# Early-fusion block on eight cores: three kinds of norm applied by VectorE in one instruction instead of VectorE and ScalarE in two

**Trace summary.** The page is one execution under the profiler, slowest core; times in us unless marked ns, Lnnn a source line. Parts: engine busy times, 40 slices in busy tenths (PEclk is TensorE's granted clock), DMA queues, the critical chain, the costliest instruction groups (busy, mean ns, idle before and its releaser), DMA issues. The chain is left out here.

```text
span 112.3 us, 1884 instructions; the slowest of 8 cores (110.6 to 112.3 us)
## 1 busy us (share of the span) xinstructions
PE 94.0 (84%) x579; PEld 64.5 (57%) x579; DVE 80.8 (72%) x232; ACT 68.5 (61%) x189; POOL 47.4 (42%) x60
## 2 busy tenths in 40 slices
PE   0954999995879699899999998789999996977880
PEld 0313794562346338548566755447776775856770
DVE  2352553989899494967689887897598998959621
ACT  4286001756677989989999997979725247223200
POOL 6100003601946199493921806440426659272500
PEclk9996569999999999999999999999999999999998
DMA  1889999100000000000000000000000000010111
GB/s 20 243 216 288 287 309 298 66 13 14 2 0 6 3 0 0 6 0 0 0 0 6 0 0 0 3 0 6 0 0 6 0 0 0 0 41 0 41 47 41
DMA packets 4766, 5.51 MB, mean 49 GB/s; under 512 B 451, under 2 KB 4099, under 8 KB 4756
## 3 DMA queue, kind: packets, MB, share of 16 engines
q1 hardware_dynamic: 4756, 5.38, 17.1%
HBM read 4.85 MB, written 0.46 MB: 47 GB/s over the span
## 5 line engine op out<-in xcount | busy, mean ns | idle before, releaser
L408 POOL TENSOR_TENSOR wn<-wf,w_scale 128x512 f32<-128x512 f32 (+2 forms) x8 | 9.6, 1220 | 14.6 <-DVE wf L645 14.6
L1074 PE MATMUL bank<-idle 128*128 128x512 bf16 x45 | 13.4, 436 | 2.8 <-DVE idle L465 2.8
L403 POOL TENSOR_TENSOR wn<-wf,w_inv 128x512 f32<-128x512 f32 (+2 forms) x8 | 8.5, 1084 | 16.5 <-DVE w_inv L636 16.5
L1040 PE MATMUL bank<-wgu_hi,fx_hi 128*113 128x512 f32 (+1 forms) x24 | 9.5, 394 | 0.3 <-DVE fx_lo L746 0.2
L1074 PEld LDWEIGHTS bank<-idle 128*128 128x128 bf16 x45 | 4.8, 110 | 8.4 <-DVE idle L465 2.8
L1040 PE MATMUL bank_a<-wd_hi,fh_hi 128*113 128x256 f32 x24 | 7.1, 294 | 2.6 <-DVE fh_lo L791 2.0
L1040 PE MATMUL bank<-wgu_hi,fx_lo 128*113 128x512 f32 (+1 forms) x24 | 9.0, 376 | 0.0
L1040 PE MATMUL bank<-wgu_lo,fx_hi 128*113 128x512 f32 (+1 forms) x24 | 9.0, 375 | 0.0
L450 POOL TENSOR_TENSOR h_quot<-h_hid,hb_inv 113x704 f32<-113x704 f32 (+2 forms) x5 | 6.6, 1332 | 5.1 <-DVE hb_inv L773 3.7
L1141 PE MATMUL bank<-wqk_sb,x_t 128*113 128x512 f32 x16 | 7.7, 606 | 1.1 <-DVE rope_n L668 0.6
L457 POOL TENSOR_TENSOR h_deq<-h_code,hb_scale 113x704 f32<-113x704 f32 (+2 forms) x5 | 5.8, 1157 | 4.7 <-DVE h_code L785 2.5
(11 more groups left out here) (193 smaller groups left out, 271.7 us busy)
## 6 DMA issues: line engine op xcount, KB each, us to landing
wp_sb<-in_wp SPq DMA_DIRECT2D x2, 384.0 KB, 7.7
wf<-in_wgu SPq DMA_DIRECT2D x1, 768.0 KB, 11.5
wf<-in_wdown SPq DMA_DIRECT2D x1, 704.0 KB, 10.2
wf<-in_wgu SPq DMA_DIRECT2D x1, 640.0 KB, 9.9
wqk_sb<-in_wqk_t SPq DMA_DIRECT2D x1, 512.0 KB, 8.7
out<-res SPq DMA_DIRECT2D x4, 112.0 KB
px<-in_patches SPq DMA_DIRECT2D x2, 216.0 KB
hx<-in_txt SPq DMA_DIRECT2D x4, 77.0 KB
```

Source lines behind the costliest of these rows:

```text
L403: pool.tensor_tensor(blocks(wn[:, pieces[n]], BLK), blocks(wf[:, pieces[n]], BLK), spread(w_inv[:, piece_blocks(n)], BLK), ALU.mult).then_ ...
L408: pool.tensor_tensor(blocks(wn[:, pieces[n]], BLK), blocks(wf[:, pieces[n]], BLK), spread(w_scale[:, piece_blocks(n)], BLK), ALU.mult).the ...
L1040: last = pe.matmul(dst, a(k), w(k), start=(n == 0), stop=(n == len(passes) - 1))
L1074: pe.matmul(warm_ps, idle_16[:, 0:P], idle_16[:], start=True, stop=True)
```

**Old kernel.**

| what | value |
|---|---|
| time, median of 3 runs | 114.47 us (114.28 to 114.54) |
| the profiled execution's own time | 114.02 us |
| its span on the slowest core | 112.3 us (the cores lie from 110.6 to 112.3) |
| PE busy | 94.0 us (84%) |
| DVE (VectorE) busy | 80.8 us (72%), 232 instructions |
| ACT (ScalarE) busy | 68.5 us (61%), 189 instructions |
| POOL (GpSimd) busy | 47.4 us (42%), 60 instructions |

**Computes.**

```python
y = _layernorm(patches, ln1_g, ln1_b)                  # the patch norm, 768 columns
y = jnp.einsum('bnd,de->bne', y, Wp) + bp
h = _layernorm(y, ln2_g, ln2_b)
h = jnp.concatenate([h, txt], axis=1)                  # 36 + 77 = 113 tokens of 256 columns
h = h + attention(_layernorm(h))                       # 16 sub-heads of q and k, RMS norm, rotary, softmax, differential
h = h + feed_forward(_layernorm(h))                    # FP4 quantised weights and inputs, 256 -> 2 x 704 -> 256

def _layernorm(x, axis=-1, eps=1e-05):
    m = jnp.mean(x, axis=axis, keepdims=True)
    v = jnp.var(x, axis=axis, keepdims=True)
    return (x - m) / jnp.sqrt(v + eps)
```

**Patch.** VectorE now applies ten norms but one: for the four attention norms (`x_norm`), the four feed forward norms (`fx_norm`) and patch tile one of two (index 0, `patch_norm`) it runs one `tensor_scalar`, (x - mean) times root, in the place in its list where it formed the shift. The nine shifts and the nine ScalarE instructions fall away. The second patch tile (index 1) keeps its shift on VectorE and its `activation` on ScalarE. `patch_normed` becomes one semaphore for each tile, as two engines now write them.

```diff
-            def patch_bias(i):
-                dve.wait_ge(on.early_rooted, i + 1)
-                dve.tensor_scalar(px_bias[i][0:PR], px_mean[i][0:PR, 0:1], px_rstd[i][0:PR], -(1.0, math.sqrt(PD))[i], ALU.mult,
+            def patch_bias():
+                dve.wait_ge(on.early_rooted, 2)
+                dve.tensor_scalar(px_bias[1][0:PR], px_mean[1][0:PR, 0:1], px_rstd[1][0:PR], -math.sqrt(PD), ALU.mult,
                                   ALU.mult).then_inc(on.patch_biased, 1)
 
-            def ln_bias(s):
+            def patch_norm():
+                dve.wait_ge(on.early_rooted, 1)
+                dve.tensor_scalar(pn[0][0:PR], px[0:PR, 0, :], px_mean[0][0:PR, 0:1], px_rstd[0][0:PR], ALU.subtract,
+                                  ALU.mult).then_inc(patch_normed[0], 1)
+
+            def x_norm(s):
                 dve.wait_ge(on.norm_rooted, s + 1)
-                dve.tensor_scalar(in_shift[s][0:T], in_mean[s][0:T, 0:1], in_rstd[s][0:T], -1.0, ALU.mult,
-                                  ALU.mult).then_inc(on.ln_biased, 1)
-
-            def out_bias(s):
+                after(dve, on.x_turned, s - 1)
+                dve.tensor_scalar(xn[s % 2][0:T], hx[s][0:T], in_mean[s][0:T, 0:1], in_rstd[s][0:T], ALU.subtract,
+                                  ALU.mult).then_inc(on.x_normed, 1)
+
+            def fx_norm(s):
                 dve.wait_ge(on.norm_rooted, NSEQ + s + 1)
-                dve.tensor_scalar(out_shift[s][0:T], out_mean[s][0:T, 0:1], res_rstd[s][0:T], -1.0, ALU.mult,
-                                  ALU.mult).then_inc(on.out_biased, 1)
+                after(dve, on.x_quoted, s - 1)
+                dve.tensor_scalar(xa[s % 2][0:T], h2[s][0:T], out_mean[s][0:T, 0:1], res_rstd[s][0:T], ALU.subtract,
+                                  ALU.mult).then_inc(on.fx_normed, 1)
...
-            def patch_norm(i):
-                act.wait_ge(on.patch_biased, i + 1)
-                act.activation(pn[i][0:PR], px[0:PR, i, :], ACT.Identity, bias=px_bias[i][0:PR],
-                               scale=px_rstd[i][0:PR]).then_inc(on.patch_normed, 1)
+            def patch_norm():
+                act.wait_ge(on.patch_biased, 1)
+                act.activation(pn[1][0:PR], px[0:PR, 1, :], ACT.Identity, bias=px_bias[1][0:PR],
+                               scale=px_rstd[1][0:PR]).then_inc(patch_normed[1], 1)
...
-            def x_norm(s):
-                act.wait_ge(on.ln_biased, s + 1)
-                after(act, on.x_turned, s - 1)
-                act.activation(xn[s % 2][0:T], hx[s][0:T], ACT.Identity, bias=in_shift[s][0:T],
-                               scale=in_rstd[s][0:T]).then_inc(on.x_normed, 1)
...
-            def fx_norm(s):
-                act.wait_ge(on.out_biased, s + 1)
-                after(act, on.x_quoted, s - 1)
-                act.activation(xa[s % 2][0:T], h2[s][0:T], ACT.Identity, bias=out_shift[s][0:T],
-                               scale=res_rstd[s][0:T]).then_inc(on.fx_normed, 1)
...
-                pe.wait_ge(on.patch_normed, i + 1)
+                pe.wait_ge(patch_normed[i], 1)
...
# vector_program: every ln_bias(s) becomes x_norm(s), every out_bias(s) becomes fx_norm(s), in the same place, and
-            s.patch_root(1); s.patch_bias(0); s.patch_bias(1); s.patch_gain(0); s.patch_gain(1); s.w_maxima(0)
+            s.patch_root(1); s.patch_norm(); s.patch_bias(); s.patch_gain(0); s.patch_gain(1); s.w_maxima(0)
# scalar_program: x_norm(0..3) and fx_norm(0..3) are gone, and
-            s.patch_square_guess(1); s.minus(); s.patch_norm(0); s.patch_norm(1); s.rows_copy(); s.token_log(0)
+            s.patch_square_guess(1); s.minus(); s.patch_norm(); s.rows_copy(); s.token_log(0)
```

More of the change, by code:

```diff
@@ L173, in early_fusion @@
         in_mean, out_mean = each("in_mean", [P, 2]), each("out_mean", [P, 2])
[L174 to L177, removed]
+        in_log, in_guess, in_square, in_check, in_rstd = (
+            each(f"in_{n}", [P, 1]) for n in ("log", "guess", "square", "check", "rstd"))
+        res_log, res_guess, res_square, res_check, res_rstd = (
+            each(f"res_{n}", [P, 1]) for n in ("log", "guess", "square", "check", "rstd"))
         xn, x_t = pair("xn", [P, D]), pair("x_t", [P, KD, T])
@@ L230, in early_fusion @@
         names = ("columns_loaded rows_loaded lambdas_loaded qk_loaded values_loaded basis_loaded projection_loaded "
-                 "constants_set wn_padded wd_padded ident_ready late_ready idle_ready patch_stats bias_placed patch_normed "
+                 "constants_set wn_padded wd_padded ident_ready late_ready idle_ready patch_stats bias_placed "
                  "patch_turned patch_gained token_multiplied token_biased token_copied token_turned token_placed "
@@ L239, in early_fusion @@
                  "hidden_made h_amaxed h_shorted h_scaled h_inverted h_quoted h_magnified h_summed h_coded h_dequantised "
-                 "h_padded ht_made ht_high ht_low down_made out_made stored patch_biased ln_biased out_biased early_logged "
+                 "h_padded ht_made ht_high ht_low down_made out_made stored patch_biased early_logged "
                  "early_guessed early_checked early_rooted early_gsquared "
@@ L249, in early_fusion @@
         patch_moments_made = [sem(f"patch_moments{i}") for i in range(PT)]
+        patch_normed = [sem(f"patch_normed{i}") for i in range(PT)]
         px_loaded = [sem(f"px_loaded{i}") for i in range(PT)]
@@ L1289, in vector_program @@
             s.token_check(0); s.token_root(0); s.token_shift(0); s.ln_sums(0); s.token_shift_all(0); s.ln_moments(0)
-            s.w_round(0); s.token_check(1); s.ln_check(0); s.token_root(1); s.ln_root(0); s.ln_bias(0); s.w_round(1)
+            s.w_round(0); s.token_check(1); s.ln_check(0); s.token_root(1); s.ln_root(0); s.x_norm(0); s.w_round(1)
             s.token_shift_all(1); s.token_shift(1); s.w_codes(0); s.w_codes(1); s.ln_sums(1); s.ln_sums(2)
             s.ln_moments(1); s.ln_moments(2); s.qk_sums(0); s.ln_sums(3); s.ln_moments(3); s.ln_check(1)
-            s.ln_check(2); s.ln_root(1); s.qk_check(0); s.ln_bias(1); s.qk_root(0); s.scale_qk(0); s.ln_root(2)
-            s.ln_bias(2); s.w_maxima(2); s.w_maxima(3); s.w_maxima(4); s.w_scales(1); s.w_inverse(1); s.qk_sums(1)
-            s.ln_check(3); s.qk_check(1); s.qk_root(1); s.ln_root(3); s.scale_qk(1); s.ln_bias(3); s.w_maxima(5)
+            s.ln_check(2); s.ln_root(1); s.qk_check(0); s.x_norm(1); s.qk_root(0); s.scale_qk(0); s.ln_root(2)
+            s.x_norm(2); s.w_maxima(2); s.w_maxima(3); s.w_maxima(4); s.w_scales(1); s.w_inverse(1); s.qk_sums(1)
+            s.ln_check(3); s.qk_check(1); s.qk_root(1); s.ln_root(3); s.scale_qk(1); s.x_norm(3); s.w_maxima(5)
             s.w_maxima(6); s.w_maxima(7); s.w_scales(2); s.qk_sums(2); s.w_inverse(2); s.qk_check(2); s.w_round(2)
@@ L1300, in vector_program @@
             s.out_sums(0); s.w_round(3); s.z_check(1); s.z_root(1); s.out_moments(0); s.o_apply(1); s.w_codes(3)
-            s.inverse_sums(2); s.ratios(2); s.out_check(0); s.mix_product(2); s.out_root(0); s.out_bias(0)
+            s.inverse_sums(2); s.ratios(2); s.out_check(0); s.mix_product(2); s.out_root(0); s.fx_norm(0)
             s.mix_sum(2); s.w_round(4); s.w_round(5); s.z_sums(2); s.w_codes(4); s.w_codes(5); s.residual(1)
@@ L1304, in vector_program @@
             s.o_apply(2); s.out_check(1); s.x_shorts(0); s.out_root(1); s.w_codes(6); s.w_codes(7); s.inverse_sums(3)
-            s.out_bias(1); s.ratios(3); s.mix_product(3); s.mix_sum(3); s.x_maxima(1); s.x_inverse(0); s.x_shorts(1)
+            s.fx_norm(1); s.ratios(3); s.mix_product(3); s.mix_sum(3); s.x_maxima(1); s.x_inverse(0); s.x_shorts(1)
             s.z_sums(3); s.x_inverse(1); s.residual(2); s.z_check(3); s.z_root(3); s.o_apply(3); s.x_rounded(0)
             s.x_codes(0); s.x_rounded(1); s.out_sums(2); s.out_moments(2); s.x_codes(1); s.residual(3); s.out_sums(3)
-            s.x_low(0); s.out_moments(3); s.out_check(2); s.out_root(2); s.out_bias(2); s.out_check(3); s.out_root(3)
-            s.out_bias(3); s.x_low(1); s.x_maxima(2); s.x_shorts(2); s.x_maxima(3); s.x_shorts(3); s.h_pads()
+            s.x_low(0); s.out_moments(3); s.out_check(2); s.out_root(2); s.fx_norm(2); s.out_check(3); s.out_root(3)
+            s.fx_norm(3); s.x_low(1); s.x_maxima(2); s.x_shorts(2); s.x_maxima(3); s.x_shorts(3); s.h_pads()
             s.x_inverse(2); s.x_inverse(3); s.hidden(0, 0); s.x_rounded(2); s.x_rounded(3); s.x_codes(2)
@@ L1321, in scalar_program @@
             s.patch_log(1); s.patch_guess(0); s.patch_guess(1); s.lambda_exp(); s.patch_square_guess(0)
-            s.patch_square_guess(1); s.minus(); s.patch_norm(0); s.patch_norm(1); s.rows_copy(); s.token_log(0)
+            s.patch_square_guess(1); s.minus(); s.patch_norm(); s.rows_copy(); s.token_log(0)
             s.token_guess(0); s.token_square_guess(0); s.token_log(1); s.w_magnitude(0); s.token_guess(1)
```

(14 more changed lines are left out.)

**Effect.** Slower: a run takes 0.65% more time than it did.

| | kernel before | changed kernel |
|---|---|---|
| time, median of 19 runs each | 114.24 us | 115.06 us |
| ratio, 95% interval | | 1.0065 (1.004 to 1.009) |
| time of the profiled execution | 114.02 us | 114.38 us |
| span of its slowest core | 112.3 us | 112.7 us |

What follows compares the result with a forecast made beforehand. It took the front as one chain and ScalarE, then VectorE, as nearly full from about 30 to 75 us. Gains of 0.75 us and 0.5 us less 0.3 us for waits made 0.95 us: 114.47 to 113.5 us, range 112.4 to 114.6 us.

Steps and rivals of the forecast that it cites:

- the front: Chain from patch norm to first q and k: to gain 0.75 us, 0.45 us at the attention norm plus 0.3 us.
- Step one: First attention norm: one VectorE instruction replaces shift and ScalarE application, ending near 25.4 us, not 25.89 us; chain gains 0.45 us.
- Step two: Patch norm: tile one on VectorE, about 0.6 us, makes the second tile and the tokeniser about 0.3 us sooner.
- Step three: Price of a 256-column norm on VectorE: taken as 0.35 us, between bounds of 0.20 us and 0.42 us.
- Step four: Middle: ScalarE loses 4.2 us, VectorE gains 1.0 us; counted as 0.5 us of relief, before 0.3 us taken back for waits.
- The way to the other side: Middle norms: GpSimd holds three or four on VectorE, 2 us lost, time 115.2 us; chance of slower 0.18.

**Why the prediction was wrong.**

The prediction was 113.5 us, faster; the changed kernel took 115.06 us against 114.24 us, ratio 1.0065 (1.004 to 1.009). The step that failed is the 0.75 us that the front was to gain at the first attention norm and the patch norm: its larger term, 0.45 us, turned into idle time of TensorE, whose price, a fall of the clock, the sum did not hold. The 0.5 us of relief in the middle did not come either.

**Main cause.** The first attention norm on VectorE lengthens an idle stretch of TensorE ahead of the first weight turning from 0.77 us to 1.40 us. On 2 of 8 cores the granted clock then fell to half, the second q and k product took 3.58 us instead of 1.94 us, and the core came 0.95 us later; the metric is the slowest of eight cores. In the profiled execution the two cores ended at 112.2 and 112.3 us, and core 7, without this fall, was the slowest at 112.7 us; it is over all executions that the fall shows in the time. In the profiled executions 11 of the 12 cores with a mean granted clock of 0.970 or 0.955 had the fall, and none of the other 52. Of all cores timed 1% have such a mean in the kernel before and 36% in the changed kernel; cores with a mean of 0.98 to 0.99 took 111.2 us in both, and those of 0.96 to 0.975 took 112.4 us against 112.2 us. With only this one norm put back on ScalarE, the other eight changes kept, the stretch was 0.76 us, no profiled core showed the fall, 7% of all cores had such a mean, and the kernel took 114.30 us against 114.30 us (ratio 1.0003, 0.9972 to 1.0034; on another chip, against the kernel before on that chip). With the norm left on VectorE and the stretch filled by three filler matmuls no profiled core showed the fall either, 14% of all cores had such a mean, and the ratio was 1.0033 (1.000 to 1.0065). Over eight kernels the fall appeared on 11 of 32 cores with the long stretch and on none of 32 with the short one. The Trainium skill, "TensorE: Matmul & The Clock Gate", Part 1, says that what governs the clock runs freely and isn't restarted when a kernel starts. The traces agree: under one program and the same 1.40 us of idle time some cores fell and others didn't.

**Step one, the chain gains 0.45 us at the first attention norm.** The mechanism was right as far as it was read: from the root to TensorE's turning took 0.75 us instead of 1.18 us. That the gain would be handed on was wrong. What comes next on TensorE waits for GpSimd's weights, and those for VectorE's rounding, which the norm pushed back by 0.2 us. So the product was done 0.4 us sooner, the weights came 0.2 us later, and the gain became idle time. From the same root to the first rotary step (VectorE's scaling of q and k) it took 0.2 us longer than before (7.08 us instead of 6.88 us). With only the first norm put back it stayed 7.08 us, with all four it was 6.88 us, so these 0.2 us come from a later norm; the second stands on VectorE directly ahead of the root for q and k.

**Step two, the patch norm brings the tokeniser 0.3 us sooner.** It did: from the first patch root to the tokeniser's first matmul took 3.5 to 4.2 us instead of 4.5 us on nearly all cores. But the tokeniser runs partly at the half clock, and the gain doesn't reach every core. On the slowest core its 24 matmuls started at 12.63 us and took 5.04 us, where those of the slowest core of before started at 12.98 us and took 4.68 us; both ended at 17.7 us. The mean granted clock from 14 to 18 us was 0.68 there and 0.73 before. Some of the gain reaches the end: with the patch norm put back the ratio rose to 1.011 (1.0063 to 1.0157, which overlaps 1.004 to 1.009), and cores with a mean clock of 0.98 to 0.99 took 111.6 us instead of 111.2 us.

**Step three, the price of a norm.** Taken as 0.35 us, it was 0.41 us, and 0.67 us instead of 0.6 us for the patch tile. The error is in the fixed part, not in the rate: 512 more columns cost 0.26 us, 0.51 ns a column, half of what a two-tensor instruction needs (0.85 us for 704 columns less 0.42 us for 256, 0.96 ns a column). The Trainium skill, "VectorE: DVE Perf Modes", the perf-mode tier table, lets a tensor-scalar instruction on fp32 in SBUF run at twice the rate of a `tensor_tensor`. The two slopes agree with it, as far as the two-tensor instruction measured here (`scalar_tensor_tensor`, one input in bf16 in the wide case) may stand for that row.

**Step four, 0.5 us of relief in the middle.** ScalarE lost 4.7 us of work, and no stretch of the path got shorter by it. The path from the first attention root to the last output addition rose from 84.8 us to 85.2 us: 0.2 us ahead of the first rotary step and 0.2 us at the first two feed forward norms, which lie on VectorE between the ratio steps of the third and the fourth sequence. Putting the feed forward norms back gave 85.0 us. The last two of them changed nothing. ScalarE was the fuller engine there, but in these two stretches VectorE's longer list set the end.

**The way to the other side** named GpSimd's hold at three or four norms and 2 us lost. Its 115.2 us lies next to the 115.06 us measured, but by luck: the mechanism that gave it was small. (Two us lost less the 0.75 us of the front give 115.7 us; 115.2 us needs the 0.5 us of relief too.) The hold is real but met one norm of eight: 1.31 us instead of 0.41 us, ending 0.15 us behind GpSimd's product. The Trainium skill, "SBUF — State Buffer", section "Who interferes with whom", has VectorE in a two-port mode and GpSimd exclude each other for a whole instruction, which this row bears out. With that norm alone put back the path gained 0.3 us, and the ratio was 1.0021 (0.9989 to 1.0053). So it is a real cost on the path, but it isn't needed for the loss: with it still there and the first norm put back the ratio was 1.0003.

**What stays open.** How the 0.75 us split: the extra falls account for all of the net loss by one run (ratio 1.0003) and for half of it by the other (1.0033), whose intervals overlap. The longer path, 0.4 us, is in both, and the front's gain works against it by an amount that no run isolates. Why only some cores fall after the same idle stretch isn't shown either. Putting the norm back also changes when TensorE's work ahead of the stretch is done, and filling the stretch adds filler, so neither run touches the clock alone.

**What to carry to other kernels.**

An operation moved to make a chain shorter must be followed to the next join: if the other input of that join comes from the engine which took the work over, the gain turns into idle time and the other input comes later. On TensorE that idle time can cost more than itself: 0.6 us more of it cost 0.95 us on the cores where the clock fell, and with eight cores the slowest one counts. Filler matmuls placed for one schedule have to be looked at again when the schedule around them moves.

**What the runs showed of the hardware that was not expected.**

In the kernel before, ScalarE started the first `q_blk` copy 0.40 us behind the last turning by TensorE on all eight cores; in the seven others it started 0.10 us behind. The profiled core of the kernel before, and core 1 of the kernel with all attention norms back:

```profile
36.45 0.79 ACT L966 ACTIVATE q_blk<-bank_b,slot_rows 128x226 f32<-128x226 f32 x2 [0.62 <-PE bank_b L1157]
```

```profile
35.92 0.79 ACT L973 ACTIVATE q_blk<-bank_b,slot_rows 128x226 f32<-128x226 f32 x2 [0.33 <-PE bank_b L1158]
```

The time from the first attention root to the last output addition is 84.65 us with all attention norms back and 84.8 us in the kernel before; this lag of 0.3 us would account for that, less the 0.2 us that the feed forward norms cost. It also hid the 0.3 us of the third attention norm, held beside GpSimd, in the comparison of before and after: both have 6.9 us between the first two rotary steps. What makes the lag isn't shown by any run.
